# Sign-weight layer: one float32 product in place of two single-pass products

**Trace summary.** One profiled execution on the slowest core, in us unless ns is written; L12 is line 12 of the kernel. 1 busy time (PEld: TensorE's weight loads), 2 busy tenths in 40 slices (PEclk: granted clock), 3 DMA queues, 4 the chain that ended last, 5 costly groups with the idle time before them and its releaser, 6 DMA issues. The chain is left out here.

```text
span 5363.0 us, 40640 instructions
## 1 busy us (share of the span) xinstructions
PE 4894.5 (91%) x14496; PEld 2343.8 (44%) x14496; DVE 3253.9 (61%) x3534; ACT 2118.5 (40%) x2856; POOL 2310.5 (43%) x1219
## 2 busy tenths in 40 slices
PE   8998889999868899968888999999999999999998
PEld 4443234477536444423333444444444344457443
DVE  1764368755447322239999999999999722103522
ACT  1564620045333211136666666666666421102211
POOL 1003420000022000019999999999999742100421
PEclk9998999999979999989999999999999999999999
DMA  2001030000010121141116446444644320001001
GB/s 75 1 1 67 32 118 24 31 13 1 9 34 1 40 71 67 50 126 49 39 42 172 135 123 178 143 128 138 178 138 133 124 75 0 24 0 40 8 16 47
DMA packets 180007, 360.85 MB, mean 67 GB/s; under 512 B 21790, under 2 KB 56734, under 8 KB 175710
## 3 DMA queue, kind: packets, MB, share of 16 engines
q1 hardware_dynamic: 171742, 330.45, 20.2%
q0 software_dynamic: 8064, 27.80, 1.4%
HBM read 300.50 MB, written 57.67 MB: 67 GB/s over the span
## 5 line engine op out<-in xcount | busy, mean ns | idle before, releaser
L2842 POOL TENSOR_TENSOR l2scan_h<-l2scan_dtx,l2scan_Bb 128x1024 f32<-128x1024 f32 x512 | 1199.1, 2361 | 31.1 <-DMA l2scan_Bb<-l_bc 15.6
L2746 PE MATMUL l2scan_yp<-l2scan_h,ident 128*128 128x512 f32 x2048 | 971.0, 607 | 115.9 <-POOL l2scan_h L2867 101.2
L2811 ACT ACTIVATE l2scan_ring<-l2scan_dt,l2scan_A 128x512 f32<-128x512 f32 x1024 | 660.3, 681 | 464.9 <-DVE l2scan_h L2923 353.3
L2746 PEld LDWEIGHTS l2scan_yp<-l2scan_h,ident 128*128 128x128 f32 x2048 | 389.1, 193 | 639.1 <-issue 480.6
L2736 PE MATMUL l2scan_low_z<-state,l2scan_Wz 128*128 128x512 f32 x1024 | 477.7, 599 | 0.7 <-DMA l2scan_Wz<-l_attn_in_z 0.4
L2867 POOL TENSOR_TENSOR l2scan_h<-l2scan_h,l2scan_Cb 128x1024 f32<-128x1024 f32 x192 | 452.5, 2357 | 8.6 <-DVE l2scan_h L2912 0.9
L2405 PE MATMUL l2in_acc<-state,l2in_W 128*128 128x512 f32 x1024 | 444.3, 594 | 11.8 <-DMA l2in_W<-l_attn_in_x 11.8
L2923 DVE TENSOR_TENSOR l2scan_h<-l2scan_ring,l2scan_Cb 128x1024 f32<-128x1024 f32 (+1 forms) x384 | 394.5, 1041 | 7.1 <-DMA l2scan_Cb<-l_bc 1.5
L2912 DVE TENSOR_TENSOR_SCAN l2scan_ring<-l2scan_ring,l2scan_carry,l2scan_h 128x512 f32<-128x512 f32 x320 | 392.8, 1273 | 0.0
L2912 DVE TENSOR_TENSOR_SCAN l2scan_ring<-l2scan_ring,l2scan_h 128x512 f32<-128x512 f32 x320 | 373.4, 1213 | 5.2 <-POOL l2scan_h L2842 5.2
L2531 PE MATMUL l2scan_oacc<-l2scan_oy,l2scan_oW 128*128 128x512 f32 x768 | 353.1, 592 | 0.0
(11 more groups left out here) (406 smaller groups left out, 7879.5 us busy)
## 6 DMA issues: line engine op xcount, KB each, us to landing
l2scan_oy<-l_y SPq DMA_DIRECT2D x192, 512.0 KB, 4.9
l2scan_Wz<-l_attn_in_z SPq DMA_DIRECT2D x64, 512.0 KB, 3.5
l2scan_oW<-l_attn_out_w SPq DMA_DIRECT2D x192, 128.0 KB, 3.2
l_xc<-l2in_xc SPq DMA_DIRECT2D x16, 1024.0 KB, 4.8
l2scan_xc<-l_xc SPq DMA_DIRECT2D x64, 256.0 KB, 5.6
l2scan_Bb<-l_bc SPq DMA_DIRECT2D x128, 128.0 KB, 6.9
l2scan_Cb<-l_bc SPq DMA_DIRECT2D x128, 128.0 KB, 8.0
l_y<-l2scan_zs SPq DMA_DIRECT2D x64, 256.0 KB, 5.5
```

What stands on the lines that cost most here:

```text
L2746: last = t.matmul(yp[:, :], K.ident[:, :], h[:, st % SLOTS, j, :], start=g == 0 and j == 0, stop=g == NSG - 1 and j == SGR - 1)
L2811: a.activation(bank(st, j), dt[:, q % 2, :], ACT.Exp, scale=A[:, ct, n:n + 1]).then_inc(dA_ok, 1)
L2842: g_.tensor_tensor(h[:, st % SLOTS], dtx[:, None, :].to_broadcast([P, SGR, NT]), Bb[:, g * SGR:(g + 1) * SGR, :], ALU.mult).then_inc(dBx_o ...
```

**Timings so far.**

| | us |
|---|---|
| median of three runs | 5374.41 |
| the runs | 5364.87, 5374.41, 5378.17 |
| span of the profiled execution, first to last instruction | 5363.0 |
| TensorE busy in the span | 4894.5 (91%) |
| VectorE busy | 3253.9 (61%) |
| GpSimd busy | 2310.5 (43%) |
| ScalarE busy | 2118.5 (40%) |

**Computes.**

```python
xf = x.reshape(-1, H)
router_logits = xf @ gate_w.T
routing = jax.nn.softmax(router_logits.astype(jnp.float32), axis=1).astype(x.dtype)
in_scale = routing @ in_channel_scale
out_scale = routing @ out_channel_scale
wb = ste_sign(weight)
out = xf * in_scale @ wb.T * out_scale + bias
```

**Change tried.** The scaled input is kept as it is, in plain float32 and for a whole chunk, in a buffer `xs` of two chunks. The high and the low part and their two buffers go, and with them the copies on ScalarE, the subtractions on VectorE and their semaphores. The sign weights are written as plain float32, and one product takes the place of two. The copy of the router's logits, which had shared a slot of `xf`, has a buffer of its own, and ScalarE no longer waits for the last low part before it.

```diff
-        self.xf = s.sb("xf", [P, 2, NT])
-        self.r = Router(s, K, self.E, self.acc_ready, stack=True, lgT=self.xf[:, 0, :])
-        self.W = s.sb("W", [P, KT, D], F32R)
+        self.r = Router(s, K, self.E, self.acc_ready, stack=True)
+        self.W = s.sb("W", [P, KT, D])
...
-        self.hi = s.sb("hi", [P, 2, KT, NT], F32R)
-        self.lo = s.sb("lo", [P, 2, KT, NT], F32R)
+        self.xs = s.sb("xs", [P, 2, KT, NT])
...
     def v_product(self, v, i, k):
         v.wait_ge(self.insc, i * KT + k + 1)
-        if i or k >= 2:
-            v.wait_ge(self.lo_ok, i * KT + k - 1)
-        v.tensor_tensor(self.xf[:, k % 2, :], cols(self.K.X, i)[:, k, :], self.scaleps[:, 0, :], ALU.mult).then_inc(self.xf_ok, 1)
-
-    def a_hi(self, a, i, k):
-        a.wait_ge(self.xf_ok, i * KT + k + 1)
         if k == 0 and i >= 2:
-            a.wait_ge(self.acc_ready, (i - 1) * KT)
-        a.activation(self.hi[:, i % 2, k, :], self.xf[:, k % 2, :], ACT.Copy).then_inc(self.hi_ok, 1)
-
-    def v_lo(self, v, i, k):
-        v.wait_ge(self.hi_ok, i * KT + k + 1)
-        v.tensor_tensor(self.lo[:, i % 2, k, :], self.xf[:, k % 2, :], self.hi[:, i % 2, k, :].bitcast(F32), ALU.subtract).then_inc(self.lo_ok, 1)
+            v.wait_ge(self.acc_ready, (i - 1) * KT)
+        v.tensor_tensor(self.xs[:, i % 2, k, :], cols(self.K.X, i)[:, k, :], self.scaleps[:, 0, :], ALU.mult).then_inc(self.xs_ok, 1)
...
             if m == 0:
-                t.wait_ge(self.lo_ok, i * KT + k + 1)
+                t.wait_ge(self.xs_ok, i * KT + k + 1)
             if k == KT // 2 and ahead is not None:
                 self.t_scale(t, i + 1, ahead + 1)
-            W = self.W[:, k, m * P:(m + 1) * P]
-            t.matmul(acc, W, self.hi[:, i % 2, k, :], start=k == 0, stop=False)
-            last = t.matmul(acc, W, self.lo[:, i % 2, k, :], start=False, stop=k == KT - 1)
+            last = t.matmul(acc, self.W[:, k, m * P:(m + 1) * P], self.xs[:, i % 2, k, :], start=k == 0, stop=k == KT - 1)
...
                 if more and m == 1:
-                    a.wait_ge(self.lo_ok, (i + 1) * KT)
                     self.r.a_lgT(a, i + 1)
```

More of the change, by code:

```diff
@@ L1903, in __init__ @@
         self.insc = s.sem("insc")
-        self.xf_ok, self.hi_ok, self.lo_ok = s.sem("xf_ok"), s.sem("hi_ok"), s.sem("lo_ok")
+        self.xs_ok = s.sem("xs_ok")
         self.outsc = s.sem("outsc")
@@ L1932, in t_scale @@
         else:
-            t.wait_ge(self.xf_ok, n)
+            t.wait_ge(self.xs_ok, n)
         t.matmul(self.scaleps[:, 0, :], self.chan[:, 0, k * P:(k + 1) * P], self.r.rT[:, i % 2, :],
@@ L1965, in v_start @@
             self.v_product(v, 0, k)
-            if k:
-                self.v_lo(v, 0, k - 1)
-        self.v_lo(v, 0, KT - 1)
         v.wait_ge(self.b_in, 16)
@@ L1978, in a_start @@
             a.activation(self.W[:, k, :], self.stage[:, (k + 2) % 4], ACT.Sign).then_inc(self.signed, 1)
-            self.a_hi(a, 0, k)
     def t_tile(self, t, i, m, acc):
@@ L2034, in v_after @@
                     self.v_product(v, i + 1, k)
[L2035 to L2038, removed]
     def scalar(self, a):
@@ L2054, in scalar @@
                     self.ln.a_std(a, i - 1)
-                if more and m >= 4:
-                    for k in (2 * (m - 4), 2 * (m - 4) + 1):
-                        self.a_hi(a, i + 1, k)
         self.ln.a_square(a, CHUNKS - 1)
```

**Forecast.** TensorE was taken to bound the sign-weight layer's chunk loop. Products +100.5, covered waits -17.5 and clock -6.0 gave +77.0 on 5374.4, so 5451 us, range 5436 to 5480.

**Effect.** The kernel now needs 1.3% more time.

| us | before | after |
|---|---|---|
| median of four runs each | 5376.29 | 5442.24 |
| the runs | 5364.87 to 5381.40 | 5440.73 to 5449.21 |
| profiled execution: time | 5364.87 | 5443.54 |
| profiled execution: span | 5363.0 | 5441.8 |
| in the span: before the first output scale | 1588.11 | 1595.05 |

The changed kernel takes 1.0128 times as long (95% interval 1.0114 to 1.0142), which on 5376.3 is 61 to 76 us; the two medians lie 65.95 apart. The forecast was +77.0, just above that interval, and 5451; the time is 5442.24, inside the range of 5436 to 5480. The two profiled executions differ by 78.8 us, but 6.9 of these lie ahead of the layer, where both programs are the same (the first experiment comes back to this). What the layer itself gained is 73.75 in the loop less 2.04 behind it: **+71.7 us**.

The account below looks back on a forecast made before the run.

Parts of the forecast that it names:

- Products: TensorE, sign-weight loop: each of 32 output tiles swaps 3.73 us of single-pass products for 6.87 us of float32, +100.5 us.
- Four full passes: Each float32 product in the loop costs four single-pass starts of 0.233 us: growth 119.4, time 5470 us; chance 0.04.
- Waits: TensorE's waits at L180, L1837 and L189 vanish behind longer tiles, two at L1934 shrink to 2.77 us: -17.5 us.
- Clock: Low clock after four loop waits lost 8.6 us; it returns, except 2.6 after one remaining wait: -6.0 us.
- Removed work and the start of the layer: Dropping 32 subtractions and 32 copies (42.5 us busy) gains nothing; the 1.58 us steps before the first tile stay: 0.
- Base: The profiled span lies 11.4 us under the runs' median of 5374.41; that difference was left standing.
- Nothing covered: Waits in the loop move with the longer tile, so the whole 100.5 us is paid: 5475 us; chance 0.08.
- More comes back: The two remaining waits cost no clock and VectorE reaches each 0.69 us earlier: +73.0, 5447 us; chance 0.07.
- The faster rival: A float32 product against -1, 0, 1 weights takes one 0.233 us start, waits grow 11.2: 5326 us; chance 0.015.

Follow-up runs that it names:

- the first experiment: The kernel before, run again with no edit: median of ten runs 5371.35 us, ratio 0.9989 to the runs beside it.

**Why the prediction was right, and where it was off.**

*Products.* Right: 6.87 us a tile as in the chain's tile, and 99.8 us by the pair of kernels with the moved layer norm, against 100.5. Four full passes at 0.233 fell with the tile of 6.87: 0.859 a product is 3.98 times the 0.216 of the bfloat16 stream. The Trainium skill (FP8 and Floating Point Precision, section TensorE Precision Notes) says four passes, and the trace agrees, if a pass is priced by that row; my rival priced it by float32r's.

*Waits.* Right: L180, L1837 and L189 are gone, and the two of L1932 start 2.77 late, as worked out from half a tile. The wait rows fell by 16.8 us; by late starts the forecast was 17.5. The 0.1 us that L180 had to spare were enough, and there was more: L153 now ends at 1664.72, 0.55 ahead of L180's start, since the addition before it (L150) took 2.36 us and not 2.76. The two runs with the late scale show what made the wait that stays.

*Clock.* This is the term that was off: "I let one of the two cost 2.6 again". Neither did, here or in the run with the work put back, so the whole 8.6 us of the earlier trace rows came back. No run shows why: waits of L180 of 2.9 us, little longer than these two of 2.61, were followed by a low clock three times out of three in the kernel before with the late scale. The loop's sum is then 100.5 - 17.5 - 8.6 = +74.4, and 73.75 was measured; the 0.65 between them stays open. The rest of the miss lies outside the stretch that I summed: L209 and what follows it are 2.0 us shorter, 1.7 of them by the clock. Together 77.0 - 71.7 = 5.3 us, which is why the forecast was high. The other 3.5 us of 5451 against 5442.24 lie within the scatter of medians: that of the kernel before was 5374.6, 5375.4 and 5377.8 beside the experiments. In the bounds of the earlier trace rows, which end 1.42 us past the start of the L198 behind the last tile, the loop is 265.6 and not the 269 that I named.

*Removed work and the start of the layer.* Right, at nothing: the run with the work put back shows the first. Of the second, L1932 starts at 1592.89 and 1594.46 before the first tile, a step of 1.57 us against the 1.58 of the earlier trace rows.

*Base.* The difference between span and median was left standing without a reason, which came out right; the first experiment shows that it is the 1.9 us outside the span and a quick run.

*Rivals.* Nothing covered and four passes fell by the waits and the tile above. More comes back was right on the clock, wrong on VectorE: with the subtractions gone the two waits were not a tenth of a microsecond shorter. In size the growth of 71.7 lies nearer to this rival's 73.0 than to my 77.0, and I gave it 0.07. The faster rival did not happen; by the run with half the products it was priced too high.

**What to carry to other kernels.**

Price a product by the distance of its starts in a row of the same type, not by the length of its record, and not by another type's pass. A dearer instruction on the engine that sets the pace also covers waits whose length is set elsewhere, so count those that stand behind a whole tile and behind half of one; the other way round, making that engine cheaper uncovers them, and the waits are to be moved first (half the products brought 16.4 us in the old order, 49.5 in the new one with its lighter preparation). Where span and median differ, look for the place of the difference in a second profile of the same program before any of it is given to the change.

**What the runs showed of the hardware that I had not expected.**

A float32r product of 512 columns starts every 0.233 us at full clock, a bfloat16 one every 0.216, and a plain float32 one takes 0.859. The Trainium skill (TensorE: Matmul & The Clock Gate, section Back-to-back issue gap) gives, for what it calls the isolated gap, columns over 2.4 GHz plus 2.5 ns, 0.216: the bfloat16 row agrees, the float32r row does not. The weight loads of float32r take 197 ns on the mean and those of bfloat16 102; that this causes the difference was not tested.

Idle time of the same length is not always followed by the same clock. L209's wait of 2.56 us was followed by 0.81 in the kernel before and by 1.00 after the change, and the two waits of 2.61 us in the changed loop by 1.00, where of six waits of 3.03 us or less in the kernel before two were followed by a low clock. With the scale late, all three waits of L180 (2.87 to 2.92 us) were followed by 0.74, and in the changed kernel with the moved layer norm L209's 2.56 us by 0.81 again. What decides between these was not settled.
